# Gate and up projections of an expert in five and a half chunks of columns, with the half chunks of two successive blocks side by side on TensorE

**Profile.** One profiled execution on the slowest core, in us unless ns is written; L12 is line 12 of the kernel. 1 busy time (PEld: TensorE's weight loads), 2 busy tenths in 40 slices (PEclk: granted clock), 3 DMA queues, 4 the chain that ended last, 5 costly groups with the idle time before them and its releaser, 6 DMA issues.

```text
span 437.8 us, 12146 instructions
## 1 busy us (share of the span) xinstructions
PE 368.3 (84%) x3951; PEld 298.4 (68%) x3951; DVE 304.5 (70%) x1017; ACT 264.6 (60%) x464; POOL 227.7 (52%) x301
## 2 busy tenths in 40 slices
PE   3608989999999998999878988878899999999173
PEld 1305667667666666676556988877899999999121
DVE  2504899989999898899997855644555555555157
ACT  2415779878888887788766754534566565565000
POOL 3010234777777777777776556655544444444200
PEclk9965999999999999999998999999999999999758
DMA  8854454557666555555403222222252222210297
GB/s 273 331 147 126 135 144 134 162 160 186 168 170 178 159 157 161 147 143 151 102 27 87 63 63 62 70 85 75 76 126 79 67 58 56 59 46 31 82 286 213
DMA packets 54158, 55.23 MB, mean 126 GB/s; under 512 B 7983, under 2 KB 47920, under 8 KB 53968
## 3 DMA queue, kind: packets, MB, share of 16 engines
q1 hardware_dynamic: 49776, 45.95, 38.8%
q0 software_dynamic: 4320, 8.50, 5.6%
HBM read 33.76 MB, written 21.12 MB: 125 GB/s over the span
## 4 chain that ended last, share of the span: by engine, by line
PE 38%; POOL 26%; issue 14%; DVE 7%; DMA 7%; another core or an unknown queue 3%; SPq 2%; ACT 2%; POOLq 0%; DVEq 0%
PE SC L664 18%; POOL queue L1434 12%; PE OB L676 10%; POOL rstd L1411 3%; POOL wog L1392 3%; PE FA L580 2%; PE SC L494 2%; POOL pl L1424 2%; POOL root L1414 2%; DMA pt<-ydram 2%; ACT pt L740 1%; DMA wm<-wmod 1%; DMA modrow<-mrow 1%; POOL pl L1421 1%
## 5 line engine op out<-in xcount | busy, mean ns | idle before, releaser
L740 ACT ACTIVATE pt<-SC 128x1536 f32<-128x1536 f32 x64 | 92.7, 1449 | 33.5 <-PE SC L494 33.0
L1469 POOL DMA_INDIRECT ydram<-ysb,xb x71 | 69.4, 978 | 76.8 <-DVE ysb L1247 66.3
L664 PE MATMUL SC<-xTs,wgu 128*128 128x128 f32 x852 | 109.1, 278 | 0.2 <-issue 0.2
L664 PEld LDWEIGHTS SC<-xTs,wgu 128*128 128x128 f32 x852 | 101.6, 193 | 0.9 <-issue 0.5
L968 DVE SCALAR_TENSOR_TENSOR pt<-pt,cst 128x1024 f32<-128x1024 f32 x64 | 78.9, 1233 | 21.5 <-ACT pt L740 18.4
L494 PE MATMUL SC<-stq,stk 24*128 24x256 f32 (+1 forms) x1024 | 62.7, 361 | 22.9 <-DMA stq<-qdram 10.2
L1434 POOL DMA_INDIRECT queue<-pl,dest x64 | 69.1, 1079 | 24.7 <-POOL pl L1424 13.3
L809 ACT ACTIVATE sg<-SC 128x384 f32<-128x384 f32 x71 | 34.7, 488 | 70.3 <-PE SC L664 54.1
L494 PEld LDWEIGHTS SC<-stq,stk 24*128 24x128 f32 x1024 | 48.3, 192 | 38.1 <-issue 15.3
L676 PE MATMUL OB<-dn,hidT 128*128 x426 | 60.6, 278 | 8.9 <-DVE ysb L1247 8.4
L1171 DVE COPY xTs<-FA 128x128 f32<-128x128 f32 x71 | 20.6, 290 | 62.4 <-PE FA L580 39.4
(11 more groups left out here) (167 smaller groups left out, 522.9 us busy)
## 6 DMA issues: line engine op xcount, KB each, us to landing
stq<-qdram SPq DMA_DIRECT2D x64, 96.0 KB
xb<-queue SPq DMA_DIRECT2D x71, 65.5 KB
qdram<-rope SPq DMA_DIRECT2D x32, 128.0 KB
stk<-krope SPq DMA_DIRECT2D x64, 64.0 KB
pt<-ydram SPq DMA_DIRECT2D x16, 256.0 KB, 5.1
bc<-modrow SPq DMA_DIRECT2D x16, 192.0 KB
gu<-gup SPq DMA_DIRECT2D x1, 2816.0 KB
xall<-x SPq DMA_DIRECT2D x4, 512.0 KB, 8.2
```

Source lines behind the costliest of these rows:

```text
L664: last = mm(GUB[b % 2][:, n, c * P:(c + 1) * P], wgu[:, b % 2, n, c * P:(c + 1) * P], xTs[:, b % DEEP, :], start=True, stop=True)
L740: af(pt[:, j, :, 0:S + P], SC[:, :, 0:S + P], ACT.Exp, scale=SCALE).then_inc(s["exp_done"], 1)
L1469: G.indirect_dma_start(ydram, bass.IndirectOffsetOnAxis(xb[:, slot(b), D + 1:D + 2].bitcast(u32), 0), ysb[:, slot(b), :], None, bounds_che ...
```

**Timings so far.**

| what | value |
|---|---|
| median of three runs | 440.24 us (437.87 to 440.32) |
| the profiled execution, its time | 439.63 us |
| the profiled execution, its span | 437.8 us |
| busy share: TensorE, VectorE, ScalarE, GpSimd | 84%, 70%, 60%, 52% |
| 210 to 300 us: TensorE, VectorE, ScalarE busy of 90 us | 76.81, 63.75, 54.03 us |
| 300 to 417 us: TensorE, VectorE, ScalarE busy of 117 us | 103.16, 60.35, 60.35 us |
| 300 to 417 us: gate and up matmuls, instructions | 564 (12 for each of 47 blocks) |
| `gate_up` matmuls in all, busy | 852 instructions, 109.1 us |

**Reference program.**

```python
for e in range(E):
    gu = jnp.einsum('bsd,hd->bsh', normed, gate_up_weight[e])
    gate, up = (gu[..., :HID], gu[..., HID:])
    hidden = jax.nn.silu(gate) * up
    out_e = jnp.einsum('bsh,dh->bsd', hidden, down_weight[e])
    moe_out = moe_out + combine[..., e, None] * out_e
```

**Modification.** The weights are laid out on the host so that gate and up parts of an expert together are 704 consecutive columns: five chunks of 128 and one of 64. The hidden columns are reordered: for 32 of them, the gate value lies at partitions 64 to 95 and the up value in another chunk at partitions 96 to 127. The 64 remaining columns, the up part of 64 hidden columns, are a matmul of 64 columns. It is not done for an even block in its own `gate_up`, but at the head of the next, odd block's, together with the odd block's own; the two write partitions 0 to 63 and 64 to 127 of one PSUM region. `hidden` on VectorE becomes two multiplications in each block (columns 0 to 255 on all partitions, and the 32-partition piece), and two multiplications of 64 partitions more after an odd block: one for the even block before and one for the odd one.

```diff
-        wgu = sb("wgu", [P, 2, 2, HW])
+        wgu = sb("wgu", [P, 2, 2 * HID])
...
+        def side(b):
+
+            return slice(P // 2 * (b % 2), P // 2 * (b % 2 + 1))
...
+            def last_half(b):
+
+                return mm(GUB[1][side(b), 1, 2 * P:HW], wgu[:, b % 2, 5 * P:2 * HID], xTs[:, b % DEEP, :],
+                          start=True, stop=True)
+
             def gate_up(b):
 
                 need(pe, s["wgu_ready"], b + 1)
                 need(pe, s["xts_ready"], b + 1)
-                need(pe, s["hid_ready"], b - 1)
+                if b % 2:
+                    need(pe, s["hid_ready"], b - 1)
+                else:
+                    need(pe, s["part_ready"], b - 1)
                 if b == 0:
                     need(pe, s["exp_done"], NQ * B)
-                for n in range(2):
-                    for c in range(3):
-                        last = mm(GUB[b % 2][:, n, c * P:(c + 1) * P], wgu[:, b % 2, n, c * P:(c + 1) * P],
-                                  xTs[:, b % DEEP, :], start=True, stop=True)
+                if b % 2:
+                    last_half(b - 1)
+                    last_half(b).then_inc(s["half_done"], 1)
+                for c in range(5):
+                    last = mm(GUB[b % 2][:, c // 3, c % 3 * P:(c % 3 + 1) * P], wgu[:, b % 2, c * P:(c + 1) * P],
+                              xTs[:, b % DEEP, :], start=True, stop=True)
+                if b % 2 == 0 and b == NBLK - 1:
+                    need(pe, s["hid_ready"], b)
+                    last = last_half(b)
                 last.then_inc(s["gu_done"], 1)
...
             def scaled(b):
 
                 need(act, s["gu_done"], b - 1)
-                af(wgu[:, b % 2, :, 0:HID],
-                   gu[:, bass.ds(expert(b) * (2 * HID), 2 * HID)].rearrange("p (n h) -> p n h", n=2), ACT.Copy,
+                if b % 2 == 0:
+                    need(act, s["half_done"], b // 2)
+                af(wgu[:, b % 2, :], gu[:, bass.ds(expert(b) * (2 * HID), 2 * HID)], ACT.Copy,
                    scale=ws[:, W_NW:W_NW + 1]).then_inc(s["wgu_ready"], 1)
...
                 need(dve, s["gu_done"], b - DEEP + 1)
+                if b >= DEEP:
+                    need(dve, s["half_done"], (b - DEEP) // 2 + 1)
                 cp(xTs[:, b % DEEP, :], XP[:, 0:P]).then_inc(s["xts_ready"], 1)
...
                 need(dve, s["y_done"], b - DEEP + 1)
-                tt(hidT[:, b % DEEP, :], sg[:, b % 2, :], GUB[b % 2][:, 1, 0:HW], ALU.mult).then_inc(s["hid_ready"], 1)
+                if b == 0:
+                    need(dve, s["z_hid"], 1)
+                tt(hidT[:, b % DEEP, 0:2 * P], sg[:, b % 2, 0:2 * P], GUB[b % 2][:, 1, 0:2 * P], ALU.mult)
+                tt(hidT[64:96, b % DEEP, 2 * P:HW], sg[64:96, b % 2, 2 * P:HW], GUB[b % 2][96:P, 0, 2 * P:HW], ALU.mult)                    .then_inc(s["part_ready"], 1)
+                if b % 2:
+                    hidden_half(b - 1)
+                if b % 2 or b == NBLK - 1:
+                    hidden_half(b)
+
+            def hidden_half(b):
+
+                need(dve, s["gu_done"], b + 1)
+                tt(hidT[0:64, b % DEEP, 2 * P:HW], sg[0:64, b % 2, 2 * P:HW], GUB[1][side(b), 1, 2 * P:HW],
+                   ALU.mult).then_inc(s["hid_ready"], 1)
...
-            G.memset(wgu[:, :, :, HID:HW], 0.0).then_inc(s["z_wgu"], 1)
+            G.memset(hidT[:, :, 2 * P:HW], 0.0).then_inc(s["z_hid"], 1)
```

More of the change, by code:

```diff
@@ L276, in adaln_kernel @@
         SUMS = {1: FA, 3: FB, 5: BK, 7: OB}
-        names2 = """table_step table_ready pad_ready padded z_wgu wgu_ready gba_in xt_done xts_ready gu_done
+        names2 = """half_done part_ready table_step table_ready pad_ready padded z_hid wgu_ready gba_in xt_done xts_ready gu_done
             sg_ready hid_ready y_done y_ready yin0 yin1 yin2 yin3 yin4 yin5 yin6 yin7
@@ L854, in emit @@
                     act.wait_ge(s["w_in"], 5 * DMA)
-                    act.wait_ge(s["z_wgu"], 1)
                     load_expert(0)
@@ L1569, in host_layout @@
     w[:, W_CT:W_CT + B] = a["L0_c"].T
-    gup = np.ascontiguousarray(a["L0_ffn_gate_up_weight"].transpose(2, 0, 1).reshape(P, E * 2 * HID))
+    unit = np.concatenate([np.arange(0, 256), np.arange(288, HID), np.arange(256, 288)])
+    both = np.concatenate([unit, HID + np.arange(256, 288), HID + np.arange(0, 256), HID + np.arange(288, HID)])
+    gup = np.ascontiguousarray(a["L0_ffn_gate_up_weight"][:, both].transpose(2, 0, 1).reshape(P, E * 2 * HID))
     dn = np.zeros((E, 3 * P, D), np.float32)
-    dn[:, 0:HID, :] = a["L0_ffn_down_weight"].transpose(0, 2, 1)
+    dn[:, 0:HID, :] = a["L0_ffn_down_weight"].transpose(0, 2, 1)[:, unit]
     dn = np.ascontiguousarray(dn.reshape(E, 3, P, D).transpose(2, 0, 1, 3).reshape(P, E * 3 * D))
```

**Outcome.** The edit cost 5.3% of the run time.

The changed kernel takes 461.45 us (median of 10 runs, 457.56 to 464.27), the kernel before 438.26 us in the 10 runs beside and before them. The ratio is 1.053, with a 95% interval of 1.049 to 1.057: it is slower, by 23 us.

What follows compares the result with a forecast made beforehand. TensorE was taken to set the expert part's pace: 5.2 to 7.8 us saved at most, some 2.5 to 3 left after VectorE's cost, perhaps 1 lost before 300 us. About 2 us less: 438.0 us, range 432.5 to 444.5.

Steps and rivals of the forecast that it cites:

- VectorE's cost: Expert part: longer hidden products delay the weighted add and the next down matmuls, giving back about 0.1 us in a pair.
- The four products: VectorE after odd blocks: about 0.34 + 0.21 us, then 0.21 us twice more, from the 0.20 us of 128-column operations.
- The time to spare before TensorE has to wait: Expert part: slack of 0.58 us between the weighted add's end and the down matmuls needing it, all used up.
- TensorE's gain: Expert part: four overlapping 64-column matmuls cost about two full ones, saving 0.22 us of 4.24 in a pair.
- A small loss in the stretch before 300 us: Before 300 us VectorE also carries routing, 71% busy: no gain counted, perhaps a loss of 1 us.
- The way to a slower time: Small multiplications cost nearer 0.3 us each, VectorE sets the pace: about 445 us; slower by over 1% had 0.23.

**Why the prediction was wrong.**

**The main cause.** About 2 us less were forecast. The changed kernel is 23 us slower because the hidden products on VectorE lengthened a loop that TensorE has to wait for. The change cuts the product of SiLU and up part of a block (384 columns in one instruction) into two pieces, and four after every second block. With the one product put back, and the half chunks of the matmuls left as the change made them (their results then go unused), the kernel took 440.78 us against 461.45. In the steady stretch, a pair of blocks then took 4.36 us against 5.18; it was 4.24 before the change. So of 0.94 us that a pair lost, 0.82 go with the products, and the 0.12 that are left are the matmuls'.

**How the loop adds up.** The loop runs from down matmuls over the next block's gate and up matmuls, SiLU, VectorE's products and its weighted add to the down matmuls two blocks later, which write the PSUM tile that the add reads. In the changed kernel's trace, for an odd block: the down matmuls and the gap before the halves 0.86 us (356.17 to 357.03), the halves 0.37, the five full chunks and the hand-over to SiLU 1.42, SiLU and its hand-over 0.53, the products 1.39, the weighted add 0.35, and 0.26 from its end to the down matmuls that had to wait for it: 5.18 us, which is the pair's time. The same loop before the change was about 3.9 us (0.67 + 1.65 + 0.52 + 0.47 + 0.35 + 0.26), for 4.24 us of TensorE work: TensorE set the pace, but with only 0.3 us to spare in two blocks. The half chunks lie in the loop too. By this sum the new products with the old matmuls would give about 4.85 us (an estimate, no such kernel was run), 0.6 us above 4.24, and the halves add the other 0.3: once the loop sets the pace, their gap and their 0.37 us count in full, not only as the 0.12 that TensorE's own work grew by. One link is not settled: the products start 0.04 us after SiLU ends (354.13), but also 0.21 us after the operation before them in VectorE's queue (353.96), which is its usual distance, and the profile's own chain goes that way. The two ways are equally long within 0.04 us.

**The step that failed: VectorE's cost.** The prediction had the right path (the weighted add comes late, the next down matmuls wait for it), but priced it at 0.1 us in a pair. TensorE stood for 0.83 us. Two terms of that sum were off:
- The four products were put at 0.97 us from the first start to the add, by the 0.20 us at which whole 128-column operations follow one another. They took 1.39, because each began in its place only when the one before had ended: the starts lie 0.43, 0.32, 0.31 and 0.33 us apart. With as many products of as many columns, but all of them on all 128 partitions (the piece of 32 partitions then goes to a tile that nobody reads), they took 0.93 us and the kernel 447.13 us, so 14 of the 23 us hang on the partitions at which they start. The Trainium skill says this in "VectorE: DVE Perf Modes", section "Two Vector instructions with no wait between them": an instruction is held until every earlier one has finished if an input starts in another group of 32 partitions than the last read of the same memory (SBUF or PSUM) did, or the output in another than the last write to it. In the steady stretch from 320 to 400 us the traces agree with it: the product on partitions 64 to 95 starts only at the end of the one before it (354.17 + 0.42 and 354.60), and an add that reads and writes from partition 0 behind a product of 64 partitions that did so too starts 0.20 us after it, although that lasts 0.28. No run here tells "another start than the one before" from "a start other than 0".
- The time to spare before TensorE has to wait was read as 0.58 us, from the end of the add to the start of the down matmuls' load in the kernel before. The add's result is taken up only 0.26 us after its end (355.91 to 356.17), so 0.32 us were to be had.

**The step that failed beside it: TensorE's gain.** The prediction let a pair save 0.22 us, since four matmul instructions of 64 columns side by side would cost as much as two full ones. The overlap itself is real: with both halves on the same columns of TensorE, and one product a block, the pair took 4.57 us against 4.36. But the change of width costs 0.20 us ahead of the halves and, by the sum, 0.15 behind them (0.37 less the 0.22 of two full instructions), 0.35 in all. That is more than the 0.22 saved: 4.24 - 0.22 + 0.35 = 4.37 us, and 4.36 was measured. With the halves and one product a block the kernel took 1.006 (1.002 to 1.010) times the time before, so without VectorE's loss there would have been no gain either. That the gaps are the price of going to another width, and not of another thing that the half chunks bring, is read from the trace and was not isolated. The Trainium skill tells of such a halt in "TensorEngine Tiling (Array Packing)", section "Key Properties": "Changing tiling mode (not just tile) drains the TensorE". The two gaps of 0.20 and 0.17 us agree with it. The attention part of the kernel before, from which the prediction took the overlap, could have hinted at the price: 16 instructions on four groups of 32 columns, two each of 256 and of 128 moving columns in a group, would take 2 x 0.22 + 2 x 0.11 = 0.66 us at the pace of the full ones, but took 0.79. The work behind them also waits for a semaphore there, so the 0.13 us may not all be this price.

**What held.** A small loss in the stretch before 300 us was forecast (perhaps 1 us). By the instruction counts the kernel before had done 24.2 blocks' gate and up matmuls by then and the changed one 23.5, about 0.7 of a block or some 2 us (one execution of each). The way to a slower time that the prediction named as its strongest (the added small multiplications cost nearer 0.3 us each, and VectorE sets the pace through the weighted add) is the mechanism that came about, with 445 us for it. Its 0.3 us was right, and the time too small: it did not sum the loop, in which each 0.1 us beyond the slack comes back in every pair.

**Why it is not the waits that the change added.** The kernel with one product a block keeps TensorE's new order and the late replacement of the weights, and took 440.78 us. With the weighted add put ahead of the two half products in the changed kernel, and nothing else touched, it took 448.81 us against 461.45. That the scaling of the next weights waits for the halves does no harm: in the changed kernel it ends at 353.37 (352.49 + 0.88), and the matmuls that need it start at 354.11. SiLU of an even block waits 0.59 us for the put-off product that reads its tile (to 355.54), but its own product starts at 356.21, 0.19 us after the operation before it in VectorE's queue, so this wait is not the last one there either.

**What to carry to other kernels.**

Before work is moved from a full engine to one that is 60% busy, sum the loop in which both wait for each other, over as many blocks as it spans and with the hand-overs (0.13 and 0.26 us from VectorE to TensorE here). Here TensorE was full and still had only 0.3 us of slack in two blocks against VectorE's latency. Cutting a VectorE operation into pieces that all start at partition 0 was cheap (384 columns as 256 and 128 held VectorE 0.07 us longer); pieces that start at other partitions than their neighbours cost their full length (0.31 to 0.43 us here instead of 0.20 to 0.34). A few narrow matmuls among full ones pay only if they save more than the gaps at both ends, 0.35 us here against 0.22 saved: leave the zeros in, or put many narrow ones together (which no run here tried).

**What the runs showed that was not expected.**

- The change of width on TensorE: the first load of 64 columns started 0.20 us later than a full one would have, and the next load of 128 columns 0.37 us after it, with 0.17 us in which no weights were loaded. Both gaps were the same with the halves side by side and on one side.
- The order of two independent operations on VectorE moved the whole kernel by 12.6 us (461.45 to 448.81), though VectorE did the same work and was busy for about two thirds of the stretch.
